# Attention on one core: the middle window's scores taken by a mask from the largest window's, two heads at a time

## What was changed

Window 14's scores are no longer products of their own: VectorE multiplies window 28's by a mask, high and low parts of both heads in one instruction, and GpSimd does the same for window 7. A unit is one chunk of two banks, one for each head, and two such pairs alternate; one more bank holds the other products. ScalarE and VectorE read both banks with one instruction. The score buffer has five slots in place of four, and the gathers of the three windows come one, two and three units after the scores. The stacked operands of the products lose one of three parts, and so 12 of 36 loads an image.

```diff
-PSUM_MASKED, MASKED = (0, 1), 2
+PSUM_MASKED, MASKED = 0, (1, 2)
...
-        RING, SLOTS = 5, 4
+        OTHER, RING, SLOTS = 4, 5, 5
...
         def lag(w):
-            return 2 * RING - 1 if w == MASKED else RING - 1
+            return 1 + w
...
+        def of_heads(u):
+            return ring[0:BP, 2 * (u % 2):2 * (u % 2) + 2, 0:width(0, u)]
...
-                for i, s, order in ((0, 1, (0, 1, 2)), (0, 2, (0, 1, 2)), (1, 0, (1, 2, 1))):
+                for i, s, order in ((0, 1, (0, 1, 2)), (1, 0, (1, 2, 1))):
...
-            def smallest(b, u, e):
+            def smallest(b, u):
+                m, at, of, to = masked(2, u)
...
-                pool.tensor_tensor(sm[:, u % SLOTS, e, :, into:into + m], sm[:, u % SLOTS, e, :, of:of + m],
-                                   mask[:, at:at + m].unsqueeze(1).broadcast_to([BP, 2, m]), ALU.mult
+                pool.tensor_tensor(sm[:, slot(b, u), :, to:to + m], sm[:, slot(b, u), :, of:of + m],
+                                   mask[:, at:at + m].unsqueeze(1).broadcast_to([BP, 4, m]), ALU.mult
                                    ).then_inc(k.s_smp, 1)
...
-            def low(b, u, e):
-                for i, (a, z) in enumerate(chunks(u)):
-                    n = chunk_at(u, e, i)
-                    dve.wait_ge(k.s_hi, since(NCH * b + n + 1))
-                    dve.scalar_tensor_tensor(sm[:, u % SLOTS, e, 1, a:z], ring[0:BP, place(n) % RING, 0:z - a],
-                                             0.0, sm[:, u % SLOTS, e, 0, a:z], ALU.max, ALU.subtract
-                                             ).then_inc(k.s_lo, 1)
+            def low(b, u):
+                m = width(0, u)
+                dve.wait_ge(k.s_hi, since(NU * b + u + 1))
+                dve.scalar_tensor_tensor(sm[:, slot(b, u), 2:4, 0:m], of_heads(u), 0.0, sm[:, slot(b, u), 0:2, 0:m],
+                                         ALU.max, ALU.subtract).then_inc(k.s_lo, 1)
+
+            def middle(b, u):
+                m, at, of, to = masked(1, u)
+                if not m:
+                    return
+                dve.wait_ge(k.s_lo, since(NU * b + u + 1))
+                if not zero(b) or u >= SLOTS:
+                    dve.wait_ge(k.s_av1, since(freed(b, 1, u)))
+                dve.tensor_tensor(sm[:, slot(b, u), :, to:to + m], sm[:, slot(b, u), :, of:of + m],
+                                  mask[:, at:at + m].unsqueeze(1).broadcast_to([BP, 4, m]), ALU.mult
+                                  ).then_inc(k.s_mid, 1)
...
-                    for e in range(2):
-                        low(b, u, e)
+                    low(b, u)
+                    if u:
+                        middle(b, u - 1)
...
+            def high(b, u):
...
+                act.wait_ge(k.s_s, since(NU * b + u + 1))
+                act.activation(sm[:, slot(b, u), 0:2, 0:width(0, u)], of_heads(u), ACT.Relu).then_inc(k.s_hi, 1)
...
+            def banks_free(b, u):
+                if zero(b) and u < 2:
+                    pe.wait_ge(k.s_vf, since(NB))
+                else:
+                    pe.wait_ge(k.s_lo, since(NU * b + u - 1))
...
+            def score(b, u):
+                p, h, t = units[u]
+                row, m = rows(0, h, t)[0], width(0, u)
+                up, down = window_reach(S // WINDOWS[PSUM_MASKED])
+                for e in range(2):
+                    bank = ring[0:BP, 2 * (u % 2) + e]
+                    for c, d in SIDES:
+                        mm = pe.matmul(bank[c:d, 0:m], stacks[:, 0, 2 * p + e, t * BP + c:t * BP + d],
+                                       stacks[:, 1, 2 * p + e, row * S:row * S + m], start=True, stop=True,
+                                       skip_group_check=True)
                     for side, edge in ((0, RB * t - down), (1, RB * t + up + 1)):
...
+                if w == 0:
+                    pe.wait_ge(k.s_lo, since(NU * b + u + 1))
+                elif w == 1:
+                    pe.wait_ge(k.s_mid, since(before(1, NU) * b + before(1, u + 1)))
                 else:
+                    pe.wait_ge(k.s_smp, since(before(2, NU) * b + before(2, u + 1)))
...
                     if u % PER == 0:
-                        pe.wait_ge(s_stack[u // PER], since(144 * (b + 1)))
-                    for e in range(2):
-                        for i in range(len(chunks(u))):
-                            n = place(chunk_at(u, e, i))
-                            bank_free(b, n, first, last)
-                            score(b, u, e, i)
-                            gathers(b, n, first)
+                        pe.wait_ge(s_stack[u // PER], since(96 * (b + 1)))
+                    banks_free(b, u)
+                    score(b, u)
+                    gathers(b, u, first)
```

More of the change, by code:

```diff
@@ L92, in constants @@
     negq = np.stack([-(RB * t + q // S) for t in range(NB)] + [-(q % S)], 1).astype(np.float32)
-    bias = np.zeros((len(PSUM_MASKED) + 1, 32, HEADS, S, S), np.float16)
+    bias = np.zeros((2, 32, HEADS, S, S), np.float16)
     bias[0, :S] = np.eye(S)[:, None, None, :]
[L96 to L99, removed]
+    up, down = window_reach(S // WINDOWS[PSUM_MASKED])
+    off = np.arange(S)[None] - np.arange(S)[:, None]
+    bias[1, :S] = np.where((off < -down) | (off > up), FORBID, 0)[:, None, None, :]
     rowa = np.zeros((128, BP), np.float16)
@@ L104, in constants @@
     rowb[:RB] = np.where(np.stack([a > u, a <= u], 1), FORBID, 0)[..., None]
[L105 to L109, removed]
+    masks = []
+    for w in MASKED:
+        up, down = window_reach(S // WINDOWS[w])
+        row = np.arange(-down, RB + up)[None] - (q // S)[:, None]
+        col = np.arange(S)[None] - (q % S)[:, None]
+        inside = [(x >= -down) & (x <= up) for x in (row, col)]
+        masks.append((inside[0][:, :, None] & inside[1][:, None, :]).astype(np.float16).reshape(BP, -1))
     return {"ident": ident, "grp": grp, "sel": sel, "p0n": p0n, "rows": rows, "negq": negq,
             "bias": bias.reshape(len(bias), 32, HEADS, PIX), "rowa": rowa,
-            "rowb": rowb.reshape(128, 2, -1), "mask": mask.reshape(BP, -1)}
+            "rowb": rowb.reshape(128, 2, -1), "mask": np.concatenate(masks, 1)}
 START = 1
@@ L1541, in width @@
             return widths[w][u]
[L1543 to L1561, removed]
+        AT = (0, HALF, 2 * HALF)
+        tall = {w: sum(window_reach(S // WINDOWS[w])) + RB for w in MASKED}
+        mask_at = {1: 0, 2: tall[1] * S}
         Y_AT = list(range(15, 23))
@@ L1568, in stage_attention @@
         others = sorted(Y_AT + QK_AT + V_AT)
-        NQK, NY, USED = len(QK_AT), len(Y_AT), NCH + len(others)
-        PLACES = -(-USED // RING) * RING
+        NQK, NY = len(QK_AT), len(Y_AT)
         QUARTER = PIX // 4
[L1573 to L1585, removed]
         def before(w, u):
@@ L1591, in lag @@
         def lag(w):
-            return 2 * RING - 1 if w == MASKED else RING - 1
-        due_at = [[(last_place(u) + lag(w), u) for u in range(NU) if width(w, u)] for w in range(NW)]
-        closing_at = [[(max(a for a, u in due_at[w] if u // NB == g) + 1, g) for g in range(HALVES)]
-                      for w in range(NW)]
+            return 1 + w
         def due(w, n):
-            return [u - NU for a, u in due_at[w] if a - PLACES == n] + [u for a, u in due_at[w] if a == n]
+            return [n - lag(w)] if n - lag(w) < NU and width(w, (n - lag(w)) % NU) else []
+        last_at = [[max(u for u in range(NU) if width(w, u) and u // NB == g) + lag(w) for g in range(HALVES)]
+                   for w in range(NW)]
         def closing(w, n):
-            at = closing_at[w]
-            return [g - HALVES for a, g in at if a - PLACES == n] + [g for a, g in at if a == n]
+            at = last_at[w]
+            return [g - HALVES for g, a in enumerate(at) if a + 1 - NU == n] + [g for g, a in enumerate(at) if a + 1 == n]
         def of_image(b, i, n):
@@ L1618, in zero, with slot, masked @@
             return isinstance(b, int) and b == 0
+        def slot(b, u):
+            return (NU * b + u) % SLOTS
+        def masked(w, u):
+            p, h, t = units[u]
+            lo, _ = rows(w, h, t)
+            at = mask_at[w] + (lo - (RB * t - window_reach(S // WINDOWS[w])[1])) * S
+            return width(w, u), at, (lo - rows(0, h, t)[0]) * S, AT[w]
         xb = sb("x", [128, 2, CT, PIX])
@@ L1638, in stage_attention @@
         v = sb("v", [BP, NB, HEADS, 2, 2 * HD], F16)
[L1639 to L1642, removed]
+        sm = sb("sm", [BP, SLOTS, 4, 2 * HALF + tall[2] * S], F16)
+        mask = sb("mask", [BP, (tall[1] + tall[2]) * S], F16)
         raw = sb("raw", [128, 2, NW, HALF])
@@ L1781, in _ @@
             pool.wait_ge(k.s_const, since(80))
-            def smallest(b, u, e):
-                p, h, t = units[u]
-                m = width(MASKED, u)
+            def smallest(b, u):
+                m, at, of, to = masked(2, u)
                 if not m:
                     return
[L1789 to L1792, removed]
```

(132 more changed lines are left out.)

17 lines of the change are left out of this document (9 added, 8 removed).

## What the kernel has to compute

```python
q = einsum('bchw,oc->bohw', x, Wq).reshape(b * h, d, Hh, Ww)     # 8 heads of 32 channels
k = einsum('bchw,oc->bohw', x, Wk).reshape(b * h, d, Hh, Ww)
v = einsum('bchw,oc->bohw', x, Wv).reshape(b * h, d, Hh, Ww)
q, k = sigmoid(q), sigmoid(k)
v = v / max(norm(v, axis=1), 1e-12)
Ik  = integral(k)
Ikv = integral(einsum('bfhw,bghw->bfghw', k, v))
for w in (1, 2, 4):
    ws   = Hh // w
    attn = einsum('bdhw,bdfhw->bfhw', q, box(Ikv, ws, Hh, Ww))
    norm = einsum('bdhw,bdhw->bhw', q, box(Ik, ws, Hh, Ww))
    outs.append(attn / (norm + 1e-06))
out = einsum('bchw,oc->bohw', concatenate(outs), Wout) + bout
```

## Baseline

| what | value |
|---|---|
| time, median of 3 executions | 4974.15 us (4971.47 to 4975.98) |
| the profiled execution | 4964.13 us, span 4962.2 us |
| mean granted TensorE clock | 0.951 |
| busy share: TensorE, VectorE, ScalarE, GpSimd | 89%, 53%, 45%, 13% |
| VectorE's subtraction (L1908) | 618.9 us, 1408 instructions |
| ScalarE's high part (L2059) | 546.8 us, 1408 instructions |
| GpSimd's mask (L1795) | 517.0 us, 640 instructions |
| score products on TensorE (L2168) | 401.5 us, 3200 instructions |

### Its profile

How to read it: one execution, slowest core, us unless ns; L and a number is a source line. 1 busy time by engine, 2 the same in 40 slices (tenths; PEclk the granted TensorE clock), 3 DMA queues, 4 the chain that set the end, 5 groups by cost and what they waited for, 6 DMA issues and landing times. The chain is left out here.

```text
span 4962.2 us, 107246 instructions
## 1 busy us (share of the span) xinstructions
PE 4418.2 (89%) x45688; PEld 3376.6 (68%) x45688; DVE 2652.1 (53%) x4275; ACT 2238.8 (45%) x4153; POOL 637.2 (13%) x756
## 2 busy tenths in 40 slices
PE   4499999999999957799999999999977888888876
PEld 2298988988989824566666766667655665656655
DVE  5644444444444166535444354443537777877775
ACT  4634334334334156424333343333327666666664
POOL 0000000000000000000000000000004545454554
PEclk9799999999999978899999999999988999999998
DMA  4322222222222053312213121131213333323331
GB/s 168 85 64 75 81 66 75 75 73 75 68 74 78 22 191 106 96 45 87 62 55 101 45 87 62 55 98 48 87 38 87 89 85 93 86 67 89 91 88 50
DMA packets 166259, 392.92 MB, mean 79 GB/s; under 512 B 39334, under 2 KB 108438, under 8 KB 161612
## 3 DMA queue, kind: packets, MB, share of 16 engines
q1 hardware_dynamic: 165804, 386.44, 26.5%
HBM read 300.32 MB, written 66.18 MB: 74 GB/s over the span
## 5 line engine op out<-in xcount | busy, mean ns | idle before, releaser
L140 PE MATMUL m_ps_y<-weights,m_hh 128*112 128x512 f16 (+1 forms) x6720 | 1355.5, 358 | 21.6 <-DVE m_hh L1404 21.6
L140 PE MATMUL l_ps_h<-l_xo,weights 128*128 128x224 f16 (+1 forms) x13824 | 1196.6, 246 | 0.6 <-ACT l_h L964 0.6
L140 PEld LDWEIGHTS l_ps_h<-l_xo,weights 128*128 128x128 f16 x13824 | 1162.9, 96 | 34.5 <-issue 0.9
L140 PEld LDWEIGHTS m_ps_y<-weights,m_hh 128*112 128x112 f16 x6720 | 838.6, 130 | 454.1 <-DVE m_hh L1404 24.7
L1908 DVE SCALAR_TENSOR_TENSOR a_sm<-a_ring,a_sm 112x392 f16<-112x392 f32 (+11 forms) x1408 | 618.9, 490 | 198.2 <-ACT a_sm L2059 193.6
L2059 ACT ACTIVATE a_sm<-a_ring 112x392 f16<-112x392 f32 (+11 forms) x1408 | 546.8, 453 | 239.9 <-PE a_ring L2181 135.6
L1795 POOL TENSOR_TENSOR a_sm<-a_sm,a_mask 112x392 f16<-112x392 f16 (+4 forms) x640 | 517.0, 819 | 574.0 <-DVE a_sm L1908 559.7
L1427 DVE TENSOR_TENSOR m_y<-m_ps_y,m_y 112x512 f16<-112x512 f32 x280 | 177.6, 637 | 712.2 <-ACT m_y L1381 712.2
L2203 PE MATMUL a_acc<-a_sm,a_v 112*64 112x392 f16 (+7 forms) x6720 | 516.1, 285 | 37.3 <-ACT a_raw L2042 11.5
L1381 ACT ACTIVATE m_y<-m_ps_y 112x512 f16<-112x512 f32 x280 | 154.3, 551 | 825.2 <-PE m_ps_y L140 825.2
L2168 PE MATMUL a_ring<-a_stacks 128*64 128x392 f16 (+18 forms) x3200 | 401.5, 308 | 107.3 <-DVE a_sm L1908 84.9
(11 more groups left out here) (175 smaller groups left out, 4111.7 us busy)
## 6 DMA issues: line engine op xcount, KB each, us to landing
l_cm<-pos_d SPq DMA_DIRECT2D x56, 882.0 KB, 6.3
m_cm<-pos_d SPq DMA_DIRECT2D x56, 882.0 KB, 6.3
a_stacks<-q_d SPq DMA_DIRECT2D x288, 98.0 KB, 2.3
h_d<-l_h SPq DMA_DIRECT2D x56, 448.0 KB, 3.2
o_h<-h_d SPq DMA_DIRECT2D x56, 448.0 KB, 3.3
m_h<-h_d SPq DMA_DIRECT2D x56, 448.0 KB, 4.0
l_row<-pos_d SPq DMA_DIRECT2D x56, 441.0 KB, 7.8
m_row<-pos_d SPq DMA_DIRECT2D x56, 441.0 KB, 6.8
```

What stands on the lines that cost most here:

```text
L140: mm = pe.matmul(out, lhs(a), rhs(b), start=start and i == 0, stop=stop and i == 2, skip_group_check=True)
```

## On the chip

The edit cost 2.1% of the run time.

The changed kernel took 5076.42 us (median of 4 executions, 5075.74 to 5079.2) against 4973.41 us of the kernel before: a ratio of 1.0208, with a 95% interval of 1.019 to 1.0226, so 103 us slower. The profiled execution has a span of 5077.3 us. The stages ahead of attention are as they were (up to 3740 us VectorE is busy 1739 us before and 1737 after); the whole difference lies behind 3740 us.

What follows compares the result with a forecast made beforehand. The prediction took a unit's cycle through two bank pairs as the bound: 138 to 145 us an image against 151, so 50 to 100 us over eight images, taken as 80. It forecast 4895 us, 4780 to 5050 in 8 of 10 cases.

Steps and rivals of the forecast that it cites:

- The subtraction on VectorE falls from 619 us to about 45 us an image, ScalarE by about 30 us an image.: Attention stage: fewer scores read from PSUM cut VectorE's subtraction from 77 to about 45 us an image, ScalarE by about 30.
- TensorE drops by 25 to 30 us an image.: Attention stage: removing the middle window's score products, 101 of 258 rows, saves TensorE some 25 to 30 us an image.
- The new multiplication costs up to 1.25 us, and 0.5 us of waiting for GpSimd.: VectorE in attention: 44 added multiplications an image, at most about 1.25 us each (55 us), plus 0.5 us waiting each (20 us).
- VectorE ends near its old total or above it.: Attention stage: after the shorter subtraction and the added multiplications, VectorE's busy total is near the old one or above.
- A unit's cycle is score, ScalarE, subtraction and delayed products, 2.3 to 2.5 us, so an image takes 138 to 145 us against 151.: Attention with two bank pairs: this chain takes 2.3 to 2.5 us, plus other products; eight images gain 50 to 100 us.
- The strongest way to the other side, VectorE paces every unit, 5055 us.: Attention: multiplication at its bound plus about 1 us waiting, 10 us more an image; slower by over 0.2% had chance 0.30.
- two pairs of banks leave fewer scores in flight: Attention stage: fewer chunks in flight cost part of the 50 to 100 us gain, so 80 was taken; no chance given.

## Looking back

### Why the prediction was wrong

The main cause: in the new form VectorE's operations that read two inputs from SBUF, and a few small ones with one, stand waiting behind GpSimd's mask, which reads SBUF too. The waits lie inside the operations' busy time: GpSimd's mask adds 217 us to VectorE in the stage, where it added 56 before, and VectorE's idle time stayed (308 us against 309). Leaving that mask out took 242 us from the changed kernel (5076.42 to 4834.08 us) but only 79 us from the kernel before (4973.41 to 4894.35 us). With GpSimd's mask replaced by fills of the same places with constants, which read nothing, the kernel took 4907.94 us: 168 of the 242 us were gone, and VectorE's multiplication went from 914 to 724 ns. The fills keep GpSimd busy for 446 us in place of the mask's 630, which may be a part of the 168, and they were not run in the kernel before.

- *The subtraction on VectorE falls from 619 us to about 45 us an image, ScalarE by about 30 us an image.* Right: 359 us in all, 45 an image, and ScalarE's reading of scores went from 547 to 311 us.
- *TensorE drops by 25 to 30 us an image.* Mis-sized: 993 to 933 us from 3740 us on, 7 us an image; even without GpSimd's mask in either form it was 974 to 876 us, 12 an image. The prediction went by the share of score rows that go, 39%, which of the busy times of score and edge products is 30 us an image. These groups did fall, by 286 us in all (402 and 210 to 231 and 95), 36 an image; but instructions in flight overlap, and TensorE as a whole fell by 60.
- *The new multiplication costs up to 1.25 us, and 0.5 us of waiting for GpSimd.* The mechanism was right and both sizes too high: 914 ns on average, 708 without GpSimd's mask, so about 0.21 us of waiting. The prediction took the wait from one line; the square and the normalising of v are of the same kind and were not counted. Without GpSimd's mask a 1568-wide multiplication takes 0.965 us on average and a 112-wide one 0.21; the difference over 1456 elements is 0.52 ns each, half of the 1.04 by which the subtraction, with its f32 input, grows from 168 to 784 elements (328 to 966 ns). The Trainium skill, VectorE: DVE Perf Modes, in "What auto-detection actually checks", says that the engine takes a doubled mode if every tensor is 16-bit with a step of one; the trace agrees with such a rate.
- *VectorE ends near its old total or above it.* Right: 913 to 1029 us. Without GpSimd's mask in either form VectorE would have got lighter, 858 to 812 us; what the mask adds to it, 56 us before and 217 after, makes 116 us more of that. Of the 217 us, 73 lie on the multiplication (322 against 249 us with and without the mask), and the other 144 on operations that the change does not touch. The low part of q and k went to 96 us (47 without the mask), the square of v to 69 (23), the normalising of v to 44 (22), and small operations with one SBUF input (a copy, a maximum and a sum with a constant) to 41 (9).
- *A unit's cycle is score, ScalarE, subtraction and delayed products, 2.3 to 2.5 us, so an image takes 138 to 145 us against 151.* This is the step that failed. It charged the wait for GpSimd to the multiplication alone, left the multiplication out of the cycle, and then let VectorE's sum, which it had itself put at or above the old, not limit anything: by its own bounds VectorE had 114 us an image, less 32 for the subtraction, plus 55 and 20, so 157, more than the time that it gave the image. VectorE came to 129 us an image, and with the 39 us that it stands idle, as many as before, that makes the measured 167 an image (1,337 us from 3740 us on) against 153. Without GpSimd's mask it is 1,096 us, 137 an image, just under the forecast: what the cycle lacked is what that mask costs.
- *The strongest way to the other side, VectorE paces every unit, 5055 us.* This is what came in the main, but that its time is near is luck: the multiplication took 0.71 us undisturbed in place of 1.25 and waited 0.21 us in place of 1, and most of the waits lie on other operations. VectorE is busy for 77% of the stage.

Why do the waits grow from 56 to 217 us? The new multiplication stands behind each subtraction, which also releases GpSimd, and waits for 73 us itself. The rest grew mostly without it. Summed over their durations, the operations that the change does not touch took 63 us more with GpSimd's mask than without it before the change and 149 us more after it; with VectorE's mask left out of the changed kernel it is still 125. One GpSimd instruction now masks both heads, 1977 ns against 819 for one head: with it cut in two, of 1111 ns each, 99 us are left of the 149, VectorE's busy time is 67 us less in all and the kernel took 5038.79 us, 38 less. What makes up the rest of the growth was not tested. GpSimd pays as well: its mask takes 630 us against 507 in the kernel without VectorE's mask.

The rival, that TensorE's order with scores behind waiting gathers sets the pace, explains little of it: with every gather a unit later the kernel took 5054.47 us, 22 us less, and TensorE's wait before gathers fell from 317 to 105 us while that before scores rose from 7 to 186. The order does matter once VectorE is light: with VectorE's mask left out, VectorE was busy for 309 us less and the kernel took 4902.7 us, only 174 less. Another rival, that two pairs of banks leave fewer scores in flight, was not tested by itself; alone it does not make the change slower, since without GpSimd's mask in either form the change saves 60 us. About 74 us that GpSimd costs even when it only fills (4907.94 us against 4834.08 without its mask) stay open in part; ScalarE's longer wait for GpSimd's normalising, 89 against 38 us, is the piece that the trace shows.

### What to carry to other kernels

Before moving work onto VectorE beside a busy GpSimd, list which operations of VectorE read SBUF twice and which of GpSimd read it at all: price the new one with the waits of everything that stands behind it in order, from rows of an existing operation of that kind (minimum against median), and do the same for the old ones, since a longer GpSimd instruction can lengthen those too. When the sum says that an engine gets no lighter and it frees the buffers, do not forecast a gain from the slack of the others. A longer instruction can save time on the engine that issues it and lengthen the waits of the engine beside it: GpSimd's mask in two instructions took 66 us more of GpSimd and 67 less of VectorE.

### What the runs showed of the hardware

VectorE's operations with two SBUF inputs waited for GpSimd instructions that read SBUF, to their very end (a square, 0.36 us at its shortest, took 2.53 us), and not for GpSimd fills: 409 ns for the square beside fills, 413 with no mask at all. The subtraction with one input in PSUM did not wait: 802 to 807 ns on average in the changed kernel, beside fills and without the mask. The Trainium skill, SBUF — State Buffer, "Who interferes with whom", states just this pair, and the trace agrees with both halves.

Some operations with one SBUF input waited as well, for the reading mask and for fills. Beside the reading mask a copy of 128 by 4 took 1820 ns on average and an f32 maximum with a constant, 112 by 56, took 2036, against 166 and 186 without it; one copy at 3985.01 us took 2.06 us and ended 0.02 us after the mask. In the kernel before, an f16 scaling of 128 by 392 that mostly takes 0.25 us once took 1.82 and ended 0.12 us after GpSimd's mask. Beside fills that scaling took 408 ns on average, the copy 628 and the maximum 522, while the square, with two SBUF inputs, did not wait. The same section of that page says that such operations can enter a mode that takes the whole shared pair; waits for both kinds of GpSimd instruction fit that. In the changed kernel none of the 64 f16 scalings waited for the reading mask (251 ns on average, 254 without the mask); why is not shown.

TensorE's granted clock in the stage was 0.88 of its full 2.4 GHz on average after and 0.91 before, with TensorE busy 933 of 1,337 us against 993 of 1,222; one gather took 300 ns on average against 285.
